# A vision transformer block on one Trainium2 core: expert routing inside the tail score tile, and another order of work on three engines

## The chip, the cores and the metric

The kernel runs on one core of a Trainium2 chip. The metric is the device time of one execution in microseconds (us), as the median of three runs: 2237.28 us (2236.91 to 2242.07). Engines are named as the profile names them: PE (matmul), DVE (vector), ACT (scalar), POOL (GpSimd) and SP (DMA issue). The times of single instructions below come from one profiled execution that took 2240.99 us.

## The reference

64 images are cut into patches, and each becomes a sequence of 198 tokens of 128 values. A layer of sparse attention follows (each query keeps only its 26 largest of 198 scores), and then a layer with 16 experts, in which each expert picks the 24 tokens with the largest affinity.

```python
attn = jnp.einsum('bhle,bhse->bhls', Q, K) / scale          # 8 heads, 198 x 198 scores each
topv, top_idx = jax.lax.top_k(attn, k)                      # k = int(5 * ln 198) = 26
sm = jax.nn.softmax(topv, axis=-1)
...
affinity = jax.nn.softmax(logits, axis=-1).transpose(0, 2, 1)   # (image, 16 experts, 198 tokens)
gating, index = jax.lax.top_k(affinity, k)                      # k = 24 tokens for each expert
x_in = jnp.take_along_axis(x[:, None, :, :], index[..., None], axis=2)
h = jax.nn.gelu(jnp.einsum('bekd,edh->bekh', x_in, w1) + b1[None, :, None, :])
x_e = jnp.einsum('bekh,ehd->bekd', h, w2) + b2[None, :, None, :]
...
out = out.at[jnp.arange(Bx)[:, None], idx_flat].add(vals_flat)
h = h + _L0_attn_ref(_layernorm(h, axis=-1), ...)
h = h + _L0_ffn_ref(_layernorm(h, axis=-1), ...)
```

## The kernel before

Images go through in 32 groups of two (G = 2), counted from 0. The attention scores of a group are 25 tiles of up to 128 rows (queries) by 198 columns (keys): for each image eight "full" tiles (one head, queries 0 to 127) and four "half" tiles (two heads, queries 128 to 191), and for both images together one "tail" tile with the last queries of all heads. In the kernel before, the tail tile is tile 0. It takes 8 queries of each head and image (TAILR = 8), which fills its 128 rows, although only 6 of the 8 are needed.

The work is a software pipeline written out by hand. Every engine runs through the same steps k, and in each step through the slots t = 0 to 24, one for each tile. In step k the tiles of group k - 1 are worked on; around them stand, by their lag, the stages of other groups: lag 0 embedding, layer norm and Q, K, V; lag 1 the tiles; lag 2 the end of attention (the product with V, the division by the softmax sums as OS times RI, the projection); lag 3 routing, gathering of tokens and the experts' first layer; lag 4 the second layer and the output. s.runs(n) says whether the group with lag n exists in this step. In the first steps and in the last three (the drain) some stages have nothing beside them.

What happens to a tile t:

- PE writes its scores into PSUM (pS, two banks, a pair of tiles in each; `score`, L1062 to L1071), a pair at a time in the slot of its first tile. It may do so once ACT has read the pair before the last.
- DVE works on pairs (the first unit has three tiles: 0, 1, 2). In four rounds it finds the eight largest values of a row (MAX8 in `found`, L686) and overwrites them with a mark (a load of the values and MATCH_REPLACE8 in `take`, L696). The two tiles alternate, so that no instruction needs the result of the one just ahead of it. `between` and `after` put small steps of other stages between the rounds.
- ACT makes the negative maxima (nmax, L997) and the exponentials (ex, L1005); in `others` it does its share of the other stages.
- POOL multiplies ex with the marks (prob, L624) in slot t + 2, behind its other work of that slot. There are five buffers of ex, left and prob (NB = 5).
- PE transposes prob in slot t + 4 (L1311), and ACT copies pairs of transposed tiles to PT.

Routing of a group (lag 3) before: in slot 4 POOL computes the affinities (L576), in slot 6 PE transposes them into PSUM (32 rows, for two images with 16 experts, by 198 tokens), in slot 5 of its own order ACT copies them to affT (L852), and in the units of tiles 7 to 10 DVE takes three rounds of MAX8 (L757), FIND_INDEX8 (L722) and, twice, MATCH_REPLACE8 (L724). A cast to float at the end of the unit of tiles 9 and 10 (L762) gives the indices free. In slot 11 POOL waits for them and makes spread (L585), then it does centre for the layer norm of the group with lag 0. In slot 12 it multiplies OS with RI (L566). Each of these stands ahead of the slot's prob.

PE's other work around the change: the embedding of the next group but one in 24 calls, spread over slots 2 to 8 by EMBED (a call is a step of the patch product or a position bias, and each float32 call shows as two matmuls in the profile); the experts' first layer in four blocks of four experts, two in slots 23 and 24 and two in slots 0 and 1 of the next step; each block of four experts shows as eight matmuls (L1086).

An engine works strictly in its own order. A wait at its head holds all that is behind it.

Of the kernel before, what the change touches and what calls it, by code (L numbers as in the profile page):

```python
# [15 lines left out]
def vit_block(nc, x, cls_tok, tok_W, tok_b, tok_token, tok_pos, Wq, bq, Wk, bk, Wv, bv, Wo, bo,  # L16
# [13 lines left out]
    LC = L // 2  # L30
# [41 lines left out]
    assert L == 198 and T == 25 and T % NB == 0 and G * H * TAILR == 128  # L72

    with ExitStack() as ctx:  # L74
# [41 lines left out]
        QMtail = sb2("QMtail", [D, G, H * TAILR])  # L116
# [14 lines left out]
        rwide = sb("rwide", [128, T - 1, E])  # L131
# [32 lines left out]
        affT = sb("affT", [G * NX, 3, L])  # L164
        route = sb("route", [G * NX, 2, CAP])
# [103 lines left out]
        affT_copied = sem("affT_copied")  # L269
        route_step = sem("route_step")  # L270
        routed = sem("routed")
        routeT_done = sem("routeT_done")
# [156 lines left out]
        def _(pool):  # L429
# [7 lines left out]
            for p in range(2):  # L437
                pool.memset(VP[p][:, :, :, :], 0.0)
                pool.memset(QM[p][:, :, :, :], 0.0).then_inc(zero_ready, 1)
# [87 lines left out]
            def body(s):  # L527
                for t in range(T):
                    if t == 19 and s.runs(0):
# [6 lines left out]
                        pool.tensor_tensor(QMtail[p][:, :, :].rearrange("p i (h r) -> p i h r", h=H),  # L536
# [10 lines left out]
                    if t == 7 and s.runs(2):  # L547

                        g = s.group(2)
                        if s.known() and g == 0:  # L550
# [4 lines left out]
                                           rinv[:, 0:1].rearrange("p (a b) -> p a b", b=1)  # L555
                                           .broadcast_to([128, G, L - 192]), ALU.mult).then_inc(tail_inv_made, 1)
                        pool.tensor_scalar(rwide[:, :, :],
                                           rinv[:, 1:T].rearrange("p (n a) -> p n a", a=1).broadcast_to([128, T - 1, E]),
                                           1.0, None, ALU.mult).then_inc(rwide_made, 1)
# [9 lines left out]
                    if t == 13 and s.runs(0):  # L569
                        refine(xn, rstd, var_exp, newton, xn_made, s.group(0))  # L570
                    if t == 4 and s.runs(3):
# [7 lines left out]
                                           .broadcast_to([LC, G, 2, NX]), ALU.mult).then_inc(aff_made, 1)  # L579
                    if t == 11 and s.runs(3):  # L580
# [5 lines left out]
                                           route[:, 0:1, :].broadcast_to([G * NX, NX, CAP]),  # L586
                                           own_exp[:, :].rearrange("p (e a) -> p e a", a=1)
                                           .broadcast_to([G * NX, NX, CAP]), ALU.mult).then_inc(spread_made, 1)
                    if t == 11 and s.runs(0):
                        g = s.group(0)  # L590
                        pool.wait_ge(h_copied, g + 1)
                        pool.wait_ge(xnT_done, past(g))
                        centre(Hs, xn, rstd, centred, g)
# [37 lines left out]
        def _(dve):  # L631
# [4 lines left out]
            def fold_and_split_biases():  # L636
# [21 lines left out]
                dve.tensor_reduce(own_row[:, :], ident[:, :].rearrange("p (i h r) -> p h i r", i=G, h=H),  # L658
# [5 lines left out]
                                  ident[:, :].rearrange("p (i h r) -> p i r h", i=G, h=H)[:, :, TAILR - (L - 192):TAILR, :],  # L664
# [10 lines left out]

            def found(q, r):
# [664 lines left out]
```

## Time and profile before

| | |
|---|---|
| median of three runs | 2237.28 us (2236.91 to 2242.07) |
| the profiled execution | 2240.99 us |
| its span, first to last instruction | 2239.1 us |
| busy: PE, DVE | 1943.1 us (87%), 2046.2 us (91%) |
| busy: ACT, POOL | 1171.2 us (52%), 1360.2 us (61%) |
| granted PE clock, mean | 0.870 of full speed |
| first MAX8 of a tile, last one | 53.98 us, 2131.67 us |

How to read it: the span has a start-up of 54 us before the first tile, 32 groups of tiles, and a drain of 107 us after the last. A granted clock of 1.00 is 2.4 GHz and 0.50 is 1.2 GHz; it has only these two levels. "Idle before" is the time that an engine stood just ahead of an instruction, with the instruction that released it; "issue" means that the profile shows nothing that it waited for. Some matmul records are missing from the trace.

### The profile page before, as it was taken

The page shows a single profiled execution, that of the slowest core. Times are in us where ns is not written, and L with a number is a line of the kernel's source. Part 1 is how long each engine was busy: PE and PEld are TensorE (multiplying, and loading weights), DVE is VectorE, ACT ScalarE, POOL GpSimd, SP SyncE. Part 2 cuts the span into 40 slices and gives each one's busy share as a digit, 9 for nine tenths or more (in the row PEclk, how much of TensorE's full clock was granted, in tenths as well). Part 3 has the DMA queues.
Part 4 walks back from the last instruction along what each step waited for, and adds up shares of the span by engine and source line. Part 5 has one row for each costly group of instructions (what it writes and reads, how often), then busy time and mean ns, then how long its engine had stood idle before and what let it go on. Part 6 is the DMA issues. An engine that isn't in the chain of part 4 may idle for free. (4 is left out here: it accounts for less than half of the span.)

```text
span 2239.1 us, 56659 instructions
## 1 busy us (share of the span) xinstructions
PE 1943.1 (87%) x13675; PEld 1624.3 (73%) x13675; DVE 2046.2 (91%) x10229; ACT 1171.2 (52%) x4012; POOL 1360.2 (61%) x2146
## 2 busy tenths in 40 slices
PE   3577899898989888999888898998989999888888
PEld 2455777777877777787777777777777777777677
DVE  1899999999999999999999999999999999999910
ACT  1344555555555555555555555555555555555532
POOL 3244666666666666666776666667566666766552
PEclk8677987999898889988898999998799898989765
DMA  9544224444332344443234444332444433340000
GB/s 136 73 55 58 39 38 55 62 62 52 53 49 42 53 62 62 55 54 47 42 52 62 62 61 52 46 52 39 62 62 60 53 46 44 47 62 13 5 4 8
DMA packets 152724, 113.92 MB, mean 51 GB/s; under 512 B 13562, under 2 KB 148072, under 8 KB 152392
## 3 DMA queue, kind: packets, MB, share of 16 engines
q1 hardware_dynamic: 152392, 110.30, 36.4%
q8 instruction: 111, 1.82, 0.4%
q14 instruction: 221, 1.81, 0.3%
HBM read 90.98 MB, written 6.49 MB: 44 GB/s over the span
## 5 line engine op out<-in xcount | busy, mean ns | idle before, releaser
L696 DVE MATCH_REPLACE8 left<-top,left 128x198 f32<-128x198 f32 x2400 | 816.0, 347 | 2.6 <-issue 2.5
L686 DVE MAX8 top<-left 128x8 f32<-128x198 f32 x2400 | 740.7, 350 | 2.4 <-issue 1.3
L624 POOL TENSOR_TENSOR prob<-left,ex 128x198 f32<-128x198 f32 x800 | 477.4, 606 | 410.4 <-DVE left L696 320.3
L1311 PE MATMUL pT<-ident,prob 128*99 128x128 f32 x1600 | 371.9, 319 | 91.5 <-POOL prob L624 91.2
L1005 ACT ACTIVATE ex<-pS,nmax 128x198 f32<-128x198 f32 x800 | 296.3, 423 | 202.7 <-DVE left L696 176.2
L1311 PEld LDWEIGHTS pT<-ident,prob 128*99 128x99 f32 x1600 | 245.5, 187 | 187.7 <-POOL prob L624 113.2
L997 ACT ACTIVATE nmax<-top 128x2 f32<-128x2 f32 (+1 forms) x384 | 78.9, 205 | 538.7 <-issue 509.4
L1024 PE MATMUL pA<-tokWT,X 126*99 126x128 f32 (+1 forms) x1280 | 291.4, 365 | 31.0 <-DMA X<-in_x_dram 31.0
L1062 PE MATMUL pS<-KT,QM 128*128 128x198 f32 x1024 | 255.7, 379 | 50.3 <-ACT ex L1005 50.3
L1024 PEld LDWEIGHTS pA<-tokWT,X 126*99 126x99 f32 (+1 forms) x1280 | 269.3, 282 | 31.8 <-DMA X<-in_x_dram 17.6
L686 DVE MAX8 top<-pS 128x8 f32<-128x198 f32 x800 | 249.0, 353 | 39.2 <-issue 38.7
L696 DVE MATCH_REPLACE8 left<-top,pS 128x198 f32<-128x198 f32 x800 | 275.5, 351 | 1.1 <-issue 0.8
L615 POOL TENSOR_SCALAR hotS<-tok_iota,slotv 96x198 f32<-96x198 f32 x256 | 265.1, 1037 | 0.0
L1062 PEld LDWEIGHTS pS<-KT,QM 128*128 128x128 f32 x1024 | 194.6, 222 | 65.0 <-ACT ex L1005 64.7
L599 POOL TENSOR_SCALAR hotG<-idxb,row_tok 99x384 f32<-99x384 f32 x128 | 157.7, 1242 | 69.7 <-ACT idxb L932 69.7
L833 ACT ACTIVATE PT<-pT 99x256 f32<-99x256 f32 x512 | 169.2, 389 | 56.2 <-PE pT L1311 56.2
L1264 PE MATMUL pD<-hotG,xn 99*128 99x384 f32 x256 | 124.3, 573 | 84.8 <-POOL hotG L599 84.7
L696 DVE MATCH_VALUE_LOAD left<-top,left 128x8 f32 x2400 | 179.5, 75 | 2.9 <-DVE top L686 1.9
L1086 PEld LDWEIGHTS pD<-XG,w1s 128*128 128x128 f32 x1024 | 176.0, 253 | 4.3 <-issue 3.6
L1086 PE MATMUL pD<-XG,w1s 128*128 128x48 f32 x1024 | 174.8, 328 | 0.0
L1264 PEld LDWEIGHTS pD<-hotG,xn 99*128 99x128 f32 x256 | 45.8, 211 | 135.9 <-POOL hotG L599 119.4
L1086 PEld LDWEIGHTS pD<-HID,w2s 128*128 128x128 f32 x1024 | 142.5, 210 | 0.4
(170 smaller groups left out, 3375.9 us busy)
## 6 DMA issues: line engine op xcount, KB each, us to landing
X<-in_x_dram SPq DMA_DIRECT2D x192, 150.1 KB
X<-in_x_dram SPq DMA_DIRECT2D x192, 149.3 KB
X<-in_x_dram SPq DMA_DIRECT2D x192, 148.5 KB
HR<-Hs SPq DMA_DIRECT2D x32, 198.0 KB
out_dram<-Y SPq DMA_DIRECT2D x32, 198.0 KB
QM<-QT SPq DMA_DIRECT2D x248, 24.8 KB, 1.9
PT<-in_L_tok_W_dram SPq DMA_DIRECT2D x1, 294.0 KB, 2.9
PT<-in_L_ffn_b_dram SPq DMA_DIRECT2D x6, 8.0 KB
```

Of the source, the lines that this page charges most:

```text
L599: pool.tensor_scalar(hotG[:, 2 * i + c, :], idxb[:, :], row_tok[:, c:c + 1], None, ALU.is_equal).then_inc(hotG_made, 1)
L615: pool.tensor_scalar(hotS[:, i, c, :], tok_iota[:, :], slotv[:, 0, i, c:c + 1], slotv[:, 1, i, c:c + 1], ALU.is_equal, ALU.mult).then_inc( ...
L624: pool.tensor_tensor(prob[:, q.buf, :], left[:, q.buf, :], ex[:, q.buf, :], ALU.mult) \
L686: dve.max(top[:, q.t, at:at + 8], src).then_inc(top_found[r], 1)
L696: dve.match_replace(left[:, q.buf, :], what, src, TAKEN).then_inc(taken[r], 1)
L833: ins = act.activation(dst[:, m.img, c, m.head - 1:m.head + 1, 0:128], src[:, :, c, :], ACT.Relu, scale=1.0 / TAKEN)
L1005: act.activation(ex[:, q.buf, :], pS[q.bank][:, q.cols], ACT.Exp, bias=nmax[:, q.t:q.t + 1]) \
L1024: ins = pe.matmul(dst, src, tokWT[0:kp, part, :], start=part == 0, stop=False)
L1062: pe.matmul(dst[:, 0:L], qm[:, q.img, q.head, 0:128], k[:, q.img, :], start=True, stop=True) \
L1086: ins = pe.matmul(pD[a][:, G * CAP * n:G * CAP * (n + 1)], w[:, e, :], rhs, start=False, stop=n == NX // 2 - 1)
L1264: ins = pe.matmul(pD[i][:, 0:SLOTS], xn2[s.parity(3)][:, 2 * i + c, :], hotG[:, 2 * i + c, :], start=c == 0, stop=c == 1)
L1311: ins = pe.transpose(pT[m.bank][0:LC, at:at + 128], prob[:, m.buf, LC * c:LC * c + LC], ident[:, :])
```

## The change

The tail tile moves from place 0 to place 8 of the 25, between the full and the half tiles of the first image. It now takes only the 6 needed queries of each head and image, in rows 32 to 127; rows 0 to 31 (ROUTE) are free. PE computes its scores with two accumulating matmuls over all 128 rows, whose stationary operand QMtail holds zeros for the first 32 columns and for the other image's rows. Then, in slot 7, PE transposes the affinities of the group with lag 3 into these 32 rows. The rounds of MAX8 and MATCH_REPLACE8 for tile 8 thus find the largest affinities too; for routing only FIND_INDEX8 remains, which stands directly behind tile 8's MAX8 in rounds 0 to 2 (`find`), and the cast in round 3 (`settle_routes`). The copy of the affinities by ACT is gone. For the last two groups, which have no tiles beside them, `route_alone` does all the steps.

The order of work: PE's expert block of slot 0 now stands ahead of the scores of tiles 1 and 2, and ahead of the wait for the last exponentials; EMBED starts in slot 3 in place of slot 2. POOL does centre ahead of spread in slot 11, and the product of OS and RI in slot 13 behind the layer norm's refine, no longer in slot 12. ACT does the squares of the layer norm in slot 9, no longer 11. With the tail tile elsewhere, the PT copies of tiles 0 and 8 are taken one tile at a time. The waits on the constant semaphore (`settle`) in `found` and `take` are gone.

```diff
-    TILES = [("tail", 0, 0)]
+    TILES = []
     for i in range(G):
         TILES += [("full", i, h) for h in range(H)]
+        TILES += [("tail", 0, 0)] if i == 0 else []
         TILES += [("half", i, h) for h in range(H // 2)]
+    TAIL = TILES.index(("tail", 0, 0))
...
-    TAILR = 64 // H
-    EMBED = (0, 0, 5, 5, 3, 3, 3, 3, 2)
+    TAILR = L - 192
+    TROWS = H * TAILR
+    ROUTE = slice(0, G * NX)
+    EMBED = (0, 0, 0, 6, 4, 4, 4, 4, 2)
...
-                    if t == 12 and s.runs(2):
-
-                        g = s.group(2)
-                        pool.wait_ge(ri_copied, g + 1)
-                        pool.wait_ge(os_copied, g + 1)
-                        pool.wait_ge(proj_done, past(g))
-                        pool.tensor_tensor(OS[:, :, :], OS[:, :, :], RI[:, :, :], ALU.mult).then_inc(o_made, 1)
...
                     if t == 11 and s.runs(0):
                         g = s.group(0)
                         pool.wait_ge(h_copied, g + 1)
                         pool.wait_ge(xnT_done, past(g))
                         centre(Hs, xn, rstd, centred, g)
+                    if t == 11 and s.runs(3):
+
+                        g = s.group(3)
+                        pool.wait_ge(routed, g + 1)
+                        pool.wait_ge(bc_done, past(G * g))
+                        pool.tensor_tensor(spread[:, :, :],
+                                           chosen[:, :].rearrange("p (a k) -> p a k", a=1)
...
+                    if t == 13 and s.runs(0):
+                        refine(xn, rstd, var_exp, newton, xn_made, s.group(0))
+                    if t == 13 and s.runs(2):
...
+                        pool.tensor_tensor(OS[:, :, :], OS[:, :, :], RI[:, :, :], ALU.mult).then_inc(o_made, 1)
...
+            def find(g, r, src):
+
+                if r == 0:
+                    dve.wait_ge(routed, g)
+                else:
+                    dve.wait_ge(route_step, 3 * g + r)
+                dve.max_index(idxu[:, 8 * r:8 * r + 8], top[ROUTE, TAIL, 8 * r:8 * r + 8], src) \
+                   .then_inc(route_step, 1)
+
+            def settle_routes(g):
+
+                dve.wait_ge(route_step, 3 * g + 3)
+                dve.wait_ge(spread_made, g)
+                dve.wait_ge(routeT_done, g)
+                dve.tensor_copy(chosen[:, :], idxu[:, :]).then_inc(routed, 1)
+
+            def route_alone(s):
+
+                g, q = s.group(3), s.tile(TAIL)
+                dve.wait_ge(affT_done, g + 1)
...
             def found(q, r):
 
-                settle(dve, q.n + 1 + q.t % 2, q.n + 1, q.n - NB + 1)
                 if r == 0:
                     dve.wait_ge(scored, q.n + 1 + q.t % 2)
                     dve.wait_ge(gathered, past(2 * q.group - (q.t < FIRST)))
+                    if q.t in (TAIL - 1, TAIL) and q.group >= 2:
+                        dve.wait_ge(affT_done, q.group - 1)
+                        dve.wait_ge(routeT_done, q.group - 2)
...
             def take(q, r):
 
-                settle(dve, q.n + 1, q.n - NB + 1)
                 dve.wait_ge(top_found[r], q.n + 1)
+                if q.t == TAIL and q.group >= 2 and r < 3:
+                    dve.wait_ge(route_step, 3 * (q.group - 2) + r + 1)
...
                         for q in tiles:
                             found(q, r)
+                        if TAIL in ts and tiles and s.runs(3):
+                            q = s.tile(TAIL)
+                            if r < 3:
+                                dve.wait_ge(top_found[r], q.n + 1)
+                                find(s.group(3), r, pS[q.bank][ROUTE, q.cols] if r == 0 else left[ROUTE, q.buf, :])
+                            else:
+                                settle_routes(s.group(3))
+                        elif TAIL in ts and r == 0 and s.runs(3):
+                            route_alone(s)
...
-                if t == 5 and s.runs(3):
-                    g = s.group(3)
-                    act.wait_ge(affT_done, g + 1)
-                    act.wait_ge(route_step, past(8 * g))
-                    act.activation(affT[:, 0, :], pO[0:G * NX, 0:L], ACT.Copy).then_inc(affT_copied, 1)
...
-                if t == 11 and s.runs(0):
+                if t == 9 and s.runs(0):
                     inv_std(xn, rstd, centred, squared, var_exp, s.group(0))
...
+                    pe.matmul(dst[:, 0:L], QMtail[q.gpar][:, 0:128], k[:, 0, :], start=True, stop=False)
+                    pe.matmul(dst[:, 0:L], QMtail[q.gpar][:, 128 - TROWS:256 - TROWS], k[:, 1, :],
+                              start=False, stop=True).then_inc(scored, 1)
+
+            def affinities(q, g):
+
+                pe.wait_ge(aff_made, g + 1)
+                for c in range(2):
+                    at = q.cols.start + LC * c
+                    ins = pe.transpose(pS[q.bank][ROUTE, at:at + LC], aff[:, c, :, :].rearrange("p i e -> p (i e)"),
+                                       ident[0:LC, 0:LC])
+                ins.then_inc(affT_done, 1)
...
                         if t:
                             score(s.tile(t + 1))
-                        else:
-                            pe.wait_ge(exp_made, past(q.n))
-                            score(s.tile(1))
-                            score(s.tile(2))
...
+                            if t == TAIL - 1 and s.runs(3):
+                                affinities(s.tile(TAIL), s.group(3))
...
+                    if t == 0 and s.runs(4):
+                        experts(0, 1, 0, XG, m1_done)
+                    if t == 0 and q.valid:
+                        pe.wait_ge(exp_made, past(q.n))
+                        score(s.tile(1))
+                        score(s.tile(2))
+                    if 3 <= t < len(EMBED) and s.runs(0) and s.group(0):
```

## Rows read from the trace of the kernel before

**Rows 1.** The page's first table: busy time, share, instructions.

```profile
PE 1943.1 (87%) x13675; PEld 1624.3 (73%) x13675; DVE 2046.2 (91%) x10229; ACT 1171.2 (52%) x4012; POOL 1360.2 (61%) x2146
```

**Rows 2.** Busy time in stretches: length, then engines, granted clock, DMA share, GB/s.

```profile
183.35:2068.41 1885.06, 1693.09 (x12297) 1420.76 (x12297) 1845.82 (x9252) 1048.95 (x3616) 1216.02 (x1911) 0.90 0.38 52
...
673.80:687.50 13.70, 13.13 (x49) 10.79 (x50) 10.78 (x55) 6.13 (x24) 9.01 (x16) 0.50 0.58 67
1025.40:1035.60 10.20, 10.17 (x46) 10.00 (x47) 10.20 (x53) 6.61 (x14) 4.18 (x6) 0.50 0.01 2
```

**Rows 3.** Timeline of DVE, start and length: routing beside tiles, and in the drain.

```profile
1048.99 0.34 DVE L757 MAX8 route<-affT 32x8 f32<-32x198 f32 x1
1049.26 0.60 DVE L686 MAX8 top<-left 128x8 f32<-128x198 f32 x2
1049.79 0.06 DVE L722 MATCH_VALUE_LOAD idxu<-route,affT 32x8 f32 x1
...
1050.13 0.06 DVE L724 MATCH_VALUE_LOAD affT<-route,affT 32x8 f32 x1
...
1050.45 0.07 DVE L696 MATCH_VALUE_LOAD left<-top,left 128x8 f32 x1
...
2140.55 0.35 DVE L757 MAX8 route<-affT 32x8 f32<-32x198 f32 x1 [0.91 <-ACT affT L852]
2141.00 0.08 DVE L722 MATCH_VALUE_LOAD idxu<-route,affT 32x8 f32 x1
```

**Rows 4.** List of waits: total us, how many, the longest.

```profile
POOL spread L585 <- DVE route L762: 169.3, 32, 5.7
...
DVE top L686 <- issue: 39.9, 36, 6.9
```

**Rows 5.** Timeline of DVE: the first MAX8 of some units, idle before in brackets.

```profile
68.91 0.64 DVE L686 MAX8 top<-pS 128x8 f32<-128x198 f32 x2 [6.93 <-issue]
...
685.58 0.64 DVE L686 MAX8 top<-pS 128x8 f32<-128x198 f32 x2 [2.73 <-issue]
...
1028.06 0.91 DVE L686 MAX8 top<-pS 128x8 f32<-128x198 f32 x3
...
1036.42 0.64 DVE L686 MAX8 top<-pS 128x8 f32<-128x198 f32 x2 [0.79 <-issue]
...
1046.57 0.63 DVE L686 MAX8 top<-pS 128x8 f32<-128x198 f32 x2
```

**Rows 6.** Timeline of PE: the start-up, then slots 0 to 7 of group 15.

```profile
65.02 2.48 PE L1024 MATMUL pA<-tokWT,X 126*99 126x128 f32 x10 [10.27 <-DMA X<-in_x_dram]
...
1025.43 1.69 PE L1062 MATMUL pS<-KT,QM 128*128 128x198 f32 x4 [1.38 <-ACT ex L1005]
...
1027.23 1.78 PE L1086 MATMUL pD<-XG,w1s 128*128 128x48 f32 x8
...
1032.78 2.34 PE L1024 MATMUL pA<-tokWT,X 126*99 126x128 f32 x10
...
1035.34 0.99 PE L1062 MATMUL pS<-KT,QM 128*128 128x198 f32 x4
...
1045.54 0.84 PE L1062 MATMUL pS<-KT,QM 128*128 128x198 f32 x4
```

**Rows 7.** Timeline of PE, slots 13 to 17 of group 9.

```profile
670.96 0.46 PE L1311 MATMUL pT<-ident,prob 128*99 128x128 f32 x2 [1.26 <-POOL prob L624]
...
674.37 0.75 PE L1311 MATMUL pT<-ident,prob 128*99 128x128 f32 x2 [1.86 <-POOL prob L624]
...
683.96 1.53 PE L1062 MATMUL pS<-KT,QM 128*128 128x198 f32 x4
```

**Rows 8.** Timeline of POOL, slots 11 and 12 of group 9.

```profile
668.19 0.82 POOL L585 TENSOR_TENSOR spread<-route,own_exp 32x384 bf16<-32x384 f32 x1 [5.54 <-DVE route L762]
...
670.30 0.60 POOL L624 TENSOR_TENSOR prob<-left,ex 128x198 f32<-128x198 f32 x1
...
673.71 0.60 POOL L624 TENSOR_TENSOR prob<-left,ex 128x198 f32<-128x198 f32 x1
```

More of the change, by code:

```diff
@@ L579, in body @@
                                            .broadcast_to([LC, G, 2, NX]), ALU.mult).then_inc(aff_made, 1)
+                    if t == 11 and s.runs(0):
+                        g = s.group(0)
+                        pool.wait_ge(h_copied, g + 1)
+                        pool.wait_ge(xnT_done, past(g))
+                        centre(Hs, xn, rstd, centred, g)
                     if t == 11 and s.runs(3):
@@ L674, in mask_first_queries @@
                        .then_inc(q_masked, 1)
+            def find(g, r, src):
[13 more added lines that the diff above has]
+                dve.wait_ge(affT_done, g + 1)
+                dve.wait_ge(gathered, 2 * NG - 1)
+                dve.wait_ge(prob_made, NT)
+                dve.wait_ge(routeT_done, g)
+                for r in range(3):
+                    src = pS[q.bank][ROUTE, q.cols] if r == 0 else left[ROUTE, q.buf, :]
+                    if r:
+                        dve.wait_ge(alone_step, 5 * (g + 2 - NG) + 2 * r)
+                    dve.max(top[ROUTE, TAIL, 8 * r:8 * r + 8], src).then_inc(alone_step, 1)
+                    dve.wait_ge(alone_step, 5 * (g + 2 - NG) + 2 * r + 1)
+                    find(g, r, src)
+                    if r < 2:
+                        dve.wait_ge(route_step, 3 * g + r + 1)
+                        dve.match_replace(left[ROUTE, q.buf, :], top[ROUTE, TAIL, 8 * r:8 * r + 8], src, TAKEN) \
+                           .then_inc(alone_step, 1)
+                settle_routes(g)
             def found(q, r):
-                settle(dve, q.n + 1 + q.t % 2, q.n + 1, q.n - NB + 1)
                 if r == 0:
@@ L830, in others @@
                     dst, src = PT[m.gpar][0:LC], pT[m.bank][0:LC, :].rearrange("p (t c r) -> p t c r", t=2, c=2)
-                    if m.kind == "full":
+                    if m.kind == "full" or m.kind == "tail":
+                        last = H - 1 if m.kind == "tail" else m.head
+                        first = last - 1 if m.kind == "full" and m.t else last
+                        sides = slice(0, last - first + 1)
                         for c in range(2):
-                            ins = act.activation(dst[:, m.img, c, m.head - 1:m.head + 1, 0:128], src[:, :, c, :],
+                            ins = act.activation(dst[:, m.img, c, first:last + 1, 0:128], src[:, sides, c, :],
                                                  ACT.Relu, scale=1.0 / TAKEN)
-                    elif m.kind == "half":
+                    if m.kind == "half":
                         for c in range(2):
@@ L1218, in body @@
                         ins.then_inc(logit_done, 1)
-                    if t == 6 and s.runs(3):
-                        g = s.group(3)
-                        pe.wait_ge(aff_made, g + 1)
-                        pe.wait_ge(lsh_made, g + 1)
-                        for c in range(2):
-                            ins = pe.transpose(pO[0:G * NX, LC * c:LC * c + LC],
-                                               aff[:, c, :, :].rearrange("p i e -> p (i e)"), ident[0:LC, 0:LC])
-                        ins.then_inc(affT_done, 1)
                     if t == 13 and s.runs(3):
@@ L1267, in body @@
                             ins.then_inc(xg_done, 1)
-                    late = t < 2
+                    late = t == 1
                     if (late and s.runs(4)) or (t >= 23 and s.runs(3)):
-                        g, a, part = s.group(4 if late else 3), int(late), (t + 1) % 2 if not late else t
+                        g, a, part = s.group(4 if late else 3), int(late), 1 if late else (t + 1) % 2
                         if not late and part == 0:
```

90 lines of the change are left out of this document (32 added, 58 removed).

## The prediction

> **What bounds the kernel now.** I read the page's first table first. DVE is busy 91% of the span, PE 87%, ACT 52%, POOL 61% [rows 1]. An average hides the two ends, so I next read busy time in stretches. From the start of group 2's tiles to the start of group 31's, 29 groups in 1885.06 us, DVE is busy 1845.82 us [rows 2]: 98%, and only 39.2 us idle. One group takes 65.0 us, 63.65 us of it busy. In that middle part time can be won in two ways: fewer instructions on DVE, or fewer of those 39 us.
>
> The busy times of the table of lines count overlapping instructions twice. The price of one more DVE instruction in a full queue is the distance from its start to the next start, not its own length. The routing's MAX8 lasts 0.34 us, but the next one starts 0.27 us later (1048.99 to 1049.26); a value load with its FIND_INDEX8 takes 0.34 us of queue (1049.79 to 1050.13), a value load with its MATCH_REPLACE8 0.32 us (1050.13 to 1050.45) [rows 3].
>
> The list of waits names DVE's idle time: 39.9 us in 36 waits ahead of the first MAX8 of a tile pair, the longest 6.93 us in the start-up [rows 4, 5]. Following the timeline of DVE group by group, I find the rest in two places, never both in one group. In 21 groups DVE stands before tiles 3 and 4, for 0.52 to 1.13 us, 17.4 us together (1036.42 is one). In six groups it stands before tiles 17 and 18, for 1.58 to 3.00 us, 13.4 us together (685.58 is one) [rows 5]. Each ends just after PE has written the pair's scores. The profile calls it "issue", but the score matmuls of tiles 3 and 4 run from 1035.34 to 1036.33 and DVE starts at 1036.42 [rows 5, 6]. So PE, with 10% of idle time, is the second bound, at these two places.
>
> PE is late there because of its clock and its order. From 1025.40 to 1035.60 the granted clock is 0.50, the 1.2 GHz level, and PE is busy all the time [rows 2]; it fell there after PE had waited 1.38 us for ACT's ex ahead of the scores of tiles 1 and 2 [rows 6]. In the six other groups it fell later: 673.80 to 687.50 at 0.50 [rows 2], after waits of 1.26 and 1.86 us for prob [rows 7]. Those come from POOL: in slot 11 it waits 5.54 us for DVE's last routing step, so prob of tile 9 comes at 670.30 and that of tile 10, behind the product with RI in slot 12, at 673.71 [rows 8]. In all groups POOL loses 169.3 us to that wait [rows 4].
>
> **The change, part by part.**
>
> *Routing in the tail tile.* Per routed group DVE loses three MAX8 and two value load and MATCH_REPLACE8 pairs: 3 x 0.27 + 2 x 0.32 = 1.45 us. The three FIND_INDEX8 and the cast stay. This holds for 30 of 32 groups; the last two have no tiles beside them and are routed alone, in the old number of steps.
>
> What comes back: FIND_INDEX8 now stands straight behind the MAX8 whose result it loads. No such pair is in the full queue before; the nearest row is the drain, where a routing MAX8 starts at 2140.55 and the load that needs it at 2141.00 [rows 3]. That is 0.45 against 0.27 us, a bubble of 0.18 us, three times: 0.54 us. The lower bound is no bubble (43.5 us saved in all), the upper one twice as many, since tile 8's load also waits for the find (0.37 us per group, 11 us saved). I take the drain row itself, as it is the same pair: 0.91 us x 30 = 27.3 us. Tile 7's load and replace stand between find and tile 8's load, 0.6 us, and cover the second dependence; without that cover it would be 0.18 us more each time.
> The Trainium skill, "VectorE: DVE Perf Modes", section "The DRAIN you can't avoid", says that a semaphore between chained Vector operations costs nothing extra, as the pipe is emptied anyway. By it there would be no bubble, and the saving would be 1.45 x 30 = 43.5 us; the two spacings in [rows 3] speak against it for these instructions.
>
> The new waits on DVE: tiles 7 and 8 wait for the affinities in PSUM. Behind that wait stand all DVE work and, through top, ACT's nmax and ex. PE already transposed the affinities before these scores, and now does so right behind them, so the sum of its work up to there is unchanged. In group 15 the scores of tiles 7 and 8 end at 1046.38 and DVE starts them at 1046.57 [rows 5, 6]: 0.19 us of margin, the tightest left. It grows by the 1.38 us that PE no longer waits in slot 0 and by one embedding less (18 ahead of slot 7, not 19; 0.2 us), and shrinks by the 0.79 us that DVE comes sooner: about 1.0 us. I cost it at nothing. ACT loses its copy of affT and gains two short PT copies: even. The waits on the constant semaphore that leave found and take issue beside running instructions: nothing.
>
> *PE's order.* One of the four expert blocks (eight matmuls, 1.78 us at the low clock [rows 6]) moves ahead of the scores of tiles 1 and 2, into the 1.38 us wait. At the high clock it about fills it. Slot 2's five embeddings (ten matmuls, 2.34 us at the low clock [rows 6]) go to slots 3 to 7. So the scores of tiles 3 and 4 come 1.4 + 2.3 = 3.7 us sooner, against stalls of at most 1.13 us: minus 17.4 us. If PE's slot 0 ran at the low clock the moved block would outlast the wait by 0.9 us, and the scores of tiles 1 and 2 would come later by that; DVE starts tile 0 at 1028.06 [rows 5], and they ended at 1027.1 (1025.43 + 1.69 [rows 6]), so that too is just covered.
>
> *POOL's and ACT's order.* The indices are now there at the end of tiles 7 and 8, one pair sooner (4.8 us), so POOL's wait of 5.5 us goes; the product with RI moves behind slot 12's prob. prob of tile 9 can start when DVE leaves the pair, at 668.2 and not 670.3, and that of tile 10 some 5 us sooner. PE's waits of 1.26 and 1.86 us go [rows 7]; they are more than the stall of 2.73 us that followed. Minus 13.4 us. ACT takes its squares in slot 9: it may stand some 0.5 us for centre, and behind it waits nmax of the next pair, which is not due before DVE has found that pair's first maxima. What is late next: hotG in slots 17 to 20, which does not reach DVE now.
>
> *Start-up.* PE now writes the scores of tiles 3 and 4 before it waits for X of group 1, which lands at 65.02 [rows 6]. DVE works on them instead of standing till 68.91 [rows 5]. The stall moves to tiles 5 and 6: from 65.02 PE needs ten embeddings (0.5 us each at the low clock: 2.48 us for ten matmuls, which are five), then tile 0's transposes and the scores, to about 71.2, where before DVE came to tiles 5 and 6 at 73.7. Minus 2.5 us. The drain keeps its order: nothing.
>
> **Sum.** The profiled execution took 2240.99 us (span 2239.1). Minus 27.3, 17.4, 13.4 and 2.5 is minus 60.6: 2180.4. It stands 3.7 us above the median, so 2176.7 in medians. I leave 3 us for stalls that come up elsewhere (a tenth of a microsecond per group): 2180.
>
> **Rivals.**
> 1. The stalls only move (chance 0.17). DVE asks for scores 3% sooner, and what PE gains by the new order it can lose to a fall of the clock elsewhere. For it: the two stalls exclude each other, so the clock falls somewhere in every group. Against it: both falls followed waits that the change removes. Time: 2237.3 - 27.3 - 2.5 = 2207.5.
> 2. No bubble behind MAX8 (0.10): 16.2 us less than the sum, 2161. Against it stands the drain row. The rule of the Trainium skill, "VectorE: DVE Perf Modes", named above gives this time.
> 3. Slower (0.04). PE, now at the high clock at the group's start, waits more in slots 9 to 14, its clock falls there in every group, and every group stalls before tiles 17 and 18 as the worst one does, 3.00 us. 30 x 3.00 - 30.8 = +59.2; 2207.5 + 59.2 = 2266.7. It decides from 2.0 us per group (30 x 2.0 = 30.8 + 29.8). For it: the six groups with a fast start all have this stall. Against it: the POOL waits that came before it are gone.
> 4. The same with about 2 us per group (0.04): within 0.3% of before.
>
> **How the numbers follow.** Forecast 0.65, rivals 0.17, 0.10, 0.04, 0.04. The range goes from below rival 2 (2158) to above rival 1 (2210) and leaves out 3 and 4 and some error of the rest. A measurement of this kernel tells apart about 0.3%: faster 0.92, within 0.04, slower 0.04.
>
> **What would show it.** In the new profile 210 routing instructions fewer on DVE (90 MAX8, 60 MATCH_REPLACE8 and their 60 loads), FIND_INDEX8 still 96; a value load 0.45 us behind its MAX8; DVE busy 62.2 us per group, and a group in 62.9 to 63.2 us; no stall at tiles 3 or 17; POOL's wait for the indices gone; the granted clock of the middle above 0.90. It is wrong if PE's waits turn up at tiles 5, 7 or 19, or if the clock falls in the middle of every group.

## The result and the profile after

The changed kernel takes 2154.26 us (median of 4 runs, 2149.22 to 2154.44) against 2237.10 of the kernel before (2235.59 to 2242.07): 0.9621 of it, with a 95% interval from 0.960 to 0.9641. That is 82.8 us less, where I had forecast 57; the time lies 4 us below my range. The profiled execution took 2154.44 us, its span is 86.4 us shorter than before. In the runs below all ratios go by fast executions; one of e9's six took 8063.88 us and is left out of its ratio.

The page's first table after the change:

```profile
PE 1903.5 (88%) x13675; PEld 1588.6 (74%) x13675; DVE 2001.5 (93%) x10019; ACT 1162.8 (54%) x4044; POOL 1361.3 (63%) x2148
```

DVE runs 210 instructions fewer than in [rows 1], as foreseen. The same 29 groups as in [rows 2], from the start of group 2's tiles to the start of group 31's:

```profile
179.24:1985.22 1805.98, 1649.93 (x12293) 1381.93 (x12293) 1802.69 (x9049) 1040.33 (x3645) 1216.48 (x1911) 0.92 0.40 54
```

They take 79.1 us less. DVE's busy time fell by 43.1 us, 1.49 per group (I had 1.45), and its idle time from 39.2 to 3.3 us. A group takes 62.27 us, not the 62.9 to 63.2 I had named. Two lines of the table of groups, three of the list of waits and one of DVE's timeline show what became of the stalls:

```profile
L741 DVE MATCH_REPLACE8 left<-top,left 128x198 f32<-128x198 f32 x2400 | 805.1, 337 | 0.2 <-issue 0.2
...
L730 DVE MAX8 top<-pS 128x8 f32<-128x198 f32 x800 | 245.6, 344 | 6.7 <-PE pS L1087 6.6
```

```profile
PE pS L1087 <- ACT ex L1030: 67.6, 61, 4.2
...
PE pT L1346 <- POOL prob L630: 33.0, 54, 2.2
...
POOL spread L586 <- DVE chosen L696: 4.1, 2, 3.6
```

```profile
70.55 0.64 DVE L730 MAX8 top<-pS 128x8 f32<-128x198 f32 x2 [5.57 <-PE pS L1087]
```

The same wait of PE for ex, before:

```profile
PE pS L1062 <- ACT ex L1005: 50.3, 35, 4.3
```

POOL's wait for the indices, 169.3 us in [rows 4], is 4.1. DVE's stall ahead of the first MAX8 of a pair is 6.7 us in all, and most of that is the start-up (5.57 us at 70.55). No stall of over 0.15 us ahead of a pair is left in groups 1 to 31. PE still waits for ex, most of it before the scores of tiles 1 and 2, and longer than before (67.6 us, not 50.3). Its clock still falls there, in 24 of the 29 groups, and it falls again while DVE works on tiles 15 to 18, also in 24 groups. But the scores come in time: DVE does not stand.

The timeline of DVE at the routing, round 0 of tiles 7 and 8 (start, length):

```profile
1006.10 0.62 DVE L730 MAX8 top<-pS 128x8 f32<-128x198 f32 x2
1006.75 0.08 DVE L688 MATCH_VALUE_LOAD idxu<-top,pS 32x8 f32 x1
1006.83 0.35 DVE L688 FIND_INDEX8 idxu<-top,pS 32x8 uint32<-32x198 f32 x1
1007.11 0.06 DVE L741 MATCH_VALUE_LOAD left<-top,pS 128x8 f32 x1
```

The second MAX8 starts at 1006.38 (1006.10 + 0.62 less its own 0.34). The load that needs it starts 0.37 us later, where without a dependence it is 0.27. The bubble is there, but it is 0.10 us, and with the load's 0.02 more of length 0.12, where I took 0.18.

### The profile page after: what moved, and what is told of

Read it like the earlier page. It is cut to its first block, busy times and chain, and to the rows that moved or that the text cites. A ratio compares the mean times of both kernels' runs of the same rounds, so it can differ in the third digit from the quotient of the medians.

```text
span 2152.7 us, 51649 instructions
## 1 busy us (share of the span) xinstructions
PE 1903.5 (88%) x13675; PEld 1588.6 (74%) x13675; DVE 2001.5 (93%) x10019; ACT 1162.8 (54%) x4044; POOL 1361.3 (63%) x2148
## 4 chain that ended last, share of the span: by engine, by line
DVE 83%; issue 8%; PE 4%; POOL 1%; SPq 1%; DMA 1%; DVEq 1%; ACT 0%; POOLq 0%
DVE left L741 45%; DVE top L730 35%; DVE idxu L688 2%; PE pD L1119 1%; SPq L375 1%; DMA X<-in_x_dram 1%; POOL prob L630 1%; PE pD L1334 1%; DVE rinv L770 0%; PE pA L1049 0%; POOL hotG L605 0%; DVEq L722 0%; PE pO L1220 0%; PE pD L1321 0%; DVEq L738 0%
## 5 line engine op out<-in xcount | busy, mean ns | idle before, releaser
L741 DVE MATCH_REPLACE8 left<-top,left 128x198 f32<-128x198 f32 x2400 | 805.1, 337 | 0.2 <-issue 0.2
L730 DVE MAX8 top<-left 128x8 f32<-128x198 f32 x2400 | 729.8, 341 | 0.0
L1346 PE MATMUL pT<-ident,prob 128*99 128x128 f32 x1600 | 356.8, 310 | 33.3 <-POOL prob L630 33.0
L1022 ACT ACTIVATE nmax<-top 128x2 f32<-128x2 f32 (+1 forms) x384 | 79.1, 206 | 561.5 <-issue 483.7
L1087 PE MATMUL pS<-KT,QM 128*128 128x198 f32 x1024 | 267.9, 387 | 68.4 <-ACT ex L1030 67.6
L1049 PE MATMUL pA<-tokWT,X 126*99 126x128 f32 (+1 forms) x1280 | 282.2, 366 | 27.5 <-DMA X<-in_x_dram 27.5
L1299 PE MATMUL pD<-hotG,xn 99*128 99x384 f32 x256 | 142.2, 648 | 77.1 <-POOL hotG L605 77.0
L864 ACT ACTIVATE PT<-pT 99x256 f32<-99x256 f32 (+1 forms) x576 | 177.3, 368 | 29.9 <-PE pT L1346 28.7
L741 DVE MATCH_VALUE_LOAD left<-top,left 128x8 f32 x2400 | 157.5, 66 | 0.1
L1119 PEld LDWEIGHTS pD<-XG,w1s 128*128 128x128 f32 x1024 | 144.3, 213 | 2.2 <-issue 0.2
L1119 PE MATMUL pD<-XG,w1s 128*128 128x48 f32 x1024 | 145.7, 290 | 0.0
```

What stands on the lines that cost most here:

```text
L730: dve.max(top[:, q.t, at:at + 8], src).then_inc(top_found[r], 1)
L741: dve.match_replace(left[:, q.buf, :], what, src, TAKEN).then_inc(taken[r], 1)
L864: ins = act.activation(dst[:, m.img, c, first:last + 1, 0:128], src[:, sides, c, :], ACT.Relu, scale=1.0 / TAKEN)
L1049: ins = pe.matmul(dst, src, tokWT[0:kp, part, :], start=part == 0, stop=False)
L1087: pe.matmul(dst[:, 0:L], qm[:, q.img, q.head, 0:128], k[:, q.img, :], start=True, stop=True) \
L1119: ins = pe.matmul(pD[a][:, G * CAP * n:G * CAP * (n + 1)], w[:, e, :], rhs, start=False, stop=n == NX // 2 - 1)
```

## The experiments

Ratios are to the kernel before, on the same chip; its medians there were 2239.8 (e1 to e4), 2239.0 (e5 to e8) and 2238.0 (e9 to e12). "Middle" is the length of groups 2 to 30 in the profiled execution: 1885.06 before, 1805.98 after. Besides the windows I read DVE's queue in order, with its entries that are no work (waits on semaphores) counted: 16956 entries before, 11974 after. A line "..." in a diff marks lines that are left out.

**The waits on the constant semaphore.** In the trace of before there is something that I had passed over. Four places of DVE's timeline:

```profile
1007.74 0.34 DVE L696 MATCH_REPLACE8 left<-top,left 128x198 f32<-128x198 f32 x1
1008.22 0.09 DVE L696 MATCH_VALUE_LOAD left<-top,left 128x8 f32 x1
...
1023.57 0.07 DVE L696 MATCH_VALUE_LOAD left<-top,pS 128x8 f32 x1
1023.84 0.36 DVE L696 MATCH_REPLACE8 left<-top,pS 128x198 f32<-128x198 f32 x1 [0.20 <-issue]
...
1039.63 0.35 DVE L696 MATCH_REPLACE8 left<-top,left 128x198 f32<-128x198 f32 x1
1040.05 0.09 DVE L696 MATCH_VALUE_LOAD left<-top,left 128x8 f32 x1
...
1055.34 0.07 DVE L696 MATCH_VALUE_LOAD left<-top,left 128x8 f32 x1
1055.57 0.36 DVE L696 MATCH_REPLACE8 left<-top,left 128x198 f32<-128x198 f32 x1 [0.16 <-issue]
```

A load follows a MATCH_REPLACE8 after 0.27 us elsewhere, here after 0.48 and 0.42; a MATCH_REPLACE8 follows its load after 0.07, here after 0.27 and 0.23. The four places are about 16 us apart. Counted in entries of DVE's queue they lie exactly 128 apart; I call such a place a crossing. The middle of the trace of before has 69 crossings that cost over 0.05 us (52 at exactly this entry, 17 at the next one), some 13 us together, start to start: 12.4 us in the one spacing at the crossing, and the rest in the spacings beside it. In the trace of after it has two.

e1:

```diff
 def found(q, r):
-    settle(dve, q.n + 1 + q.t % 2, q.n + 1, q.n - NB + 1)
 def take(q, r):
-    settle(dve, q.n + 1, q.n - NB + 1)
```

> The kernel before without the waits on the constant semaphore in found and take on DVE; nothing else changes. Theory (entries): the small gaps of DVE in the trace of before, 0.05 to 0.27 us at every 128th instruction, 12.8 us in the middle part without the large stalls, come from the number of entries in DVE's queue, and about 4800 of these are such waits. Without them the gaps go and the time falls by 8 to 15 us, to about 2222 to 2229. Rival 1 (free): a wait on a semaphore that is long met costs nothing, and the small gaps have another cause: within 2 us of before, the gaps stay. Rival 2 (absorbed): the small gaps go, but the stalls before tiles 3 and 4 and before tiles 17 and 18 grow by as much, as PE sets their end: within 4 us of before, with longer stalls.

Measured: 2235.28, ratio 0.9979 (0.9969 to 0.9989). No crossing costs over 0.05 us any more. In the profiled execution the middle is 9.8 us shorter: the stalls before tiles 3 and 4 grew from 17.4 us to 22.6 (20 groups), those before tiles 17 and 18 fell from 13.4 to 10.3 (five groups). That execution (2230.40 us) was 4.9 us below the median of its twelve, and by the medians 4 to 5 us are left of the whole. It is rival 2 in part: the gaps are gone, and part of what that gave went into waiting for PE; how much of it in the median execution, no trace shows.

e5 puts the two waits into the changed kernel, e9 only the second:

```diff
 def found(q, r):
+    settle(dve, q.n + 1 + q.t % 2, q.n + 1, q.n - NB + 1)
 def take(q, r):
+    settle(dve, q.n + 1, q.n - NB + 1)
```

> The changed kernel with the waits on the constant semaphore put back into found and take on DVE, nothing else. Theory (entries): the gaps at every 128th instruction are back, some 50 to 70 of 0.05 to 0.27 us: slower than the changed kernel by 8 to 15 us, 2162 to 2169. Rival (free): within 2 us of 2154.

Measured: 2170.02, ratio 0.9683 (0.9667 to 0.9698): 14 to 16 us slower than the changed kernel. The middle of e5 in the view of windows (columns as in [rows 2]):

```profile
183.60:2004.95 1821.35, 1662.80 (x12306) 1395.74 (x12306) 1808.60 (x9049) 1037.95 (x3645) 1213.47 (x1911) 0.92 0.40 54
```

> The changed kernel with the waits on the constant semaphore put back into take alone, not into found: part of the dose of the run with both, which cost 16 us (15.4 us in groups 2 to 30 of its trace) for 4770 more entries in DVE's queue. Theory 1 (each entry costs): the cost goes with the number of entries that come back, 3.2 ns each: for a third to a half of them 5 to 8 us, 2159 to 2162. Theory 2 (threshold): as long as DVE's queue is not short of entries at its blocks of 128, nothing is lost: within 2 us of 2154, and no gaps at multiples of 128.

The middle of e9:

```profile
181.71:1996.24 1814.53, 1655.01 (x12307) 1390.71 (x12306) 1805.76 (x9050) 1039.26 (x3645) 1216.48 (x1911) 0.92 0.39 54
```

e9 took 2164.94, ratio 0.9673 (0.966 to 0.9685). Its middle is 8.55 us longer than that of after, e5's 15.4. Both run the same 9049 instructions in the middle as the kernel after, so each spacing can be set against its twin. Nearly the whole difference lies at the crossings, with one spacing on either side: 15.3 us of e5's 15.4 (83 crossings over 0.05 us), and in e9 8.8 us against 8.55 (44). With 2370 entries more that is 3.6 ns each, with 4770 it is 3.2. The threshold of theory 2 does not lie above these.

e10 has each of them twice:

```diff
 def found(q, r):
+    settle(dve, q.n + 1 + q.t % 2, q.n + 1, q.n - NB + 1)
+    settle(dve, q.n + 1 + q.t % 2, q.n + 1, q.n - NB + 1)
 def take(q, r):
+    settle(dve, q.n + 1, q.n - NB + 1)
+    settle(dve, q.n + 1, q.n - NB + 1)
```

> The changed kernel with two waits on the constant semaphore in each found and each take: twice the dose, some 9500 to 11000 entries more than in the changed kernel. Theory 1 (each entry costs, 3.2 ns): 30 to 36 us more than 2154, 2184 to 2190. Theory 2 (threshold): more than proportional, as each block of 128 entries is now used up in about 12 us and every crossing costs: 2195 or more. Rival (free once one is there): 2170, as with one.

Its middle:

```profile
182.49:2020.22 1837.73, 1669.91 (x12305) 1399.30 (x12305) 1820.61 (x9050) 1035.26 (x3645) 1213.38 (x1911) 0.91 0.39 53
```

Measured: 2192.03, ratio 0.9795 (0.9782 to 0.9808), between the two theories. Only 6400 entries came (I had 9500 and more), so 31.7 us are 5.0 ns each, more than in proportion. All 106 spacings that are over 0.05 us too long, also the longest of 0.3 us and more, lie within three entries behind a crossing, and give 21.2 us; with the spacings around them it is some 23.5 us. The other 8 us are spread over the rest of the queue in pieces too small to place.

**The orders alone.** e2 is the kernel before with PE's order of the change:

```diff
-EMBED = (0, 0, 5, 5, 3, 3, 3, 3, 2)
+EMBED = (0, 0, 0, 6, 4, 4, 4, 4, 2)
...
-else:
-    pe.wait_ge(exp_made, past(q.n))
-    score(s.tile(1))
-    score(s.tile(2))
...
+if t == 0 and s.runs(4):
+    experts(0, 1, 0, XG, m1_done)
+if t == 0 and q.valid:
+    pe.wait_ge(exp_made, past(q.n))
+    score(s.tile(1))
+    score(s.tile(2))
-if 2 <= t < len(EMBED) and s.runs(0) and s.group(0):
+if 3 <= t < len(EMBED) and s.runs(0) and s.group(0):
...
-late = t < 2
+late = t == 1
...
```

> The kernel before with PE's new order alone (one expert block ahead of the scores of tiles 1 and 2, no embedding in slot 2). Theory: the stalls before tiles 3 and 4 in 21 groups go (17.4 us) and the start-up gives 2.5 us: about 2217. Rival (moved): PE has as much work as before and its clock falls elsewhere; stalls before tiles 7 and 8 or 17 and 18 take their place in those groups: 2230 or more, at most 7 us gained.

Measured: 2230.67, ratio 0.9959 (0.9939 to 0.998), 9 us. The stalls before tiles 3 and 4 are gone in groups 2 to 30, and those before tiles 17 and 18 grew from 6 groups and 13.4 us to 11 groups and 24.4 us. One of them, in the timelines of PE and DVE and in windows:

```profile
476.28 0.74 PE L1312 MATMUL pT<-ident,prob 128*99 128x128 f32 x2 [1.86 <-POOL prob L624]
...
485.86 1.53 PE L1062 MATMUL pS<-KT,QM 128*128 128x198 f32 x4
```

```profile
487.49 0.64 DVE L686 MAX8 top<-pS 128x8 f32<-128x198 f32 x2 [3.03 <-issue]
```

```profile
440.00:470.00 30.00, 28.11 (x236) 24.73 (x236) 29.72 (x153) 16.24 (x48) 15.18 (x24) 0.89 0.30 38
472.00:478.00 6.00, 4.08 (x26) 3.66 (x25) 6.00 (x31) 4.84 (x21) 3.75 (x10) 0.81 0.99 109
478.00:488.00 10.00, 10.00 (x42) 8.05 (x41) 6.97 (x35) 3.62 (x16) 5.74 (x8) 0.50 0.71 84
```

PE waited 1.86 us for prob, its granted clock went to the 1.2 GHz level, and the scores of tiles 17 and 18 came late. The rival was right on the move: as long as POOL's part stands, a good part of the stall goes to where PE waits next.

e3 is the kernel before with the new order of POOL and ACT. In POOL's slot 11 centre moves ahead of spread (left out of the lines here), the product with RI moves, and so do ACT's squares:

```diff
-if t == 12 and s.runs(2):
+if t == 13 and s.runs(2):
     ...
     pool.tensor_tensor(OS[:, :, :], OS[:, :, :], RI[:, :, :], ALU.mult).then_inc(o_made, 1)
...
-if t == 11 and s.runs(0):
+if t == 9 and s.runs(0):
     inv_std(xn, rstd, centred, squared, var_exp, s.group(0))
```

> The kernel before with the new order of GpSimd and ACT alone (centre ahead of spread, the product with RI in slot 13, the squares in slot 9). GpSimd still waits for the routing in slot 11. Theory: centre gets out of the shadow of that wait and prob of tile 10 no longer stands behind the product: part of the 13.4 us of stalls before tiles 17 and 18 goes, between 5 and 13 us: 2224 to 2232. Rival 1: the wait for the last routing step is what delays prob, and the order does nothing as long as it stands: within 3 us of before. Rival 2: centre now sits in front of spread and prob of tile 9 and makes them later by its length: slower by up to 6 us.

Measured: 2230.69, ratio 0.9962 (0.9947 to 0.9977), 8 to 9 us. In the profiled execution the stalls before tiles 17 and 18 are gone, though POOL still waits 131.1 us for the indices. The list of waits, and PE's wait for prob in the kernel before:

```profile
POOL spread L581 <- DVE route L762: 131.1, 32, 5.5
...
PE pT L1311 <- POOL prob L624: 31.1, 34, 2.6
```

```profile
PE pT L1311 <- POOL prob L624: 91.2, 78, 3.2
```

PE's wait for prob went from 91.2 us to 31.1. So it was not POOL's wait by itself that made these stalls, but the wait together with what stood behind it ahead of prob, centre and the product with RI (that ACT's squares had no part in it was not tried apart). Before tiles 3 and 4, 18 groups still stand, 14.5 us. This execution took 2224.20 us, the shortest of the six and 6.5 below their median, so some of the stalls may be left in the others.

e7 is the changed kernel with the old order of POOL and ACT:

```diff
-if t == 13 and s.runs(2):
+if t == 12 and s.runs(2):
     ...
     pool.tensor_tensor(OS[:, :, :], OS[:, :, :], RI[:, :, :], ALU.mult).then_inc(o_made, 1)
...
-if t == 9 and s.runs(0):
+if t == 11 and s.runs(0):
     inv_std(xn, rstd, centred, squared, var_exp, s.group(0))
```

> The changed kernel with the old order of GpSimd and ACT (spread ahead of centre, the product with RI in slot 12, the squares in slot 11). The indices are still there a pair sooner, so GpSimd has no wait for them. Theory: that wait was the cause of the stalls before tiles 17 and 18, and the order alone is worth little: within 4 us of 2154. Rival: the product in slot 12 holds prob of tile 10 back, PE waits for it and its clock falls; stalls before tiles 17 and 18 come up in some groups: 6 to 15 us more.

Measured: 2153.18, ratio 0.9618 (0.9601 to 0.9635), and a middle of 1806.45: no difference. With the indices there in time the stalls go without the new order; by the trace of e3 they go with the new order too, without the indices in time.

e6 is the changed kernel with PE's old order:

```diff
-EMBED = (0, 0, 0, 6, 4, 4, 4, 4, 2)
+EMBED = (0, 0, 5, 5, 3, 3, 3, 3, 2)
...
-if t == 0 and s.runs(4):
-    experts(0, 1, 0, XG, m1_done)
...
-if 3 <= t < len(EMBED) and s.runs(0) and s.group(0):
+if 2 <= t < len(EMBED) and s.runs(0) and s.group(0):
...
-late = t == 1
+late = t < 2
...
```

> The changed kernel with PE's old order (all expert blocks behind the scores, embeddings from slot 2 on). Theory: the stalls before tiles 3 and 4 are back, and larger than before, as DVE needs about 2.5 us less for a group: 21 to 29 groups of 0.5 to 2 us: 15 to 45 us more, about 2180, plus 2.5 us at the start. Rival (not needed): with POOL's wait gone PE starts each group with more of a lead, and the old order costs under 5 us: 2159.

Measured: 2175.32, ratio 0.9709 (0.9695 to 0.9723), some 20 us slower than the changed kernel. Its DVE timeline in one group:

```profile
506.44 0.64 DVE L730 MAX8 top<-pS 128x8 f32<-128x198 f32 x2 [1.21 <-PE pS L1087]
...
517.00 0.64 DVE L730 MAX8 top<-pS 128x8 f32<-128x198 f32 x2 [0.48 <-PE pS L1104]
```

It stands before tiles 3 and 4 in 13 groups (11.2 us) and then before tiles 7 and 8 in 14 (7.4 us), which are the waits for the affinities. The margin there that I had worked out is real only with the new order.

**The routing.** e4 is the changed kernel with the edits of e5, e6 and e7 together, which leaves the routing; e11 is the kernel before with those of e1, e2 and e3, which is everything but the routing.

> The changed kernel with the waits on the constant semaphore back in found and take, and with the old orders of PE, GpSimd and ACT: the routing in the tail tile alone. Theory (sum): 1.45 us less of instructions per group, and bubbles behind MAX8 of 0.12 us (as the trace of after shows them), three per group: 30 x 1.09 = 33 us less, about 2204, if the stalls stay as they are. As prob no longer waits for the routing, part of the 13.4 us before tiles 17 and 18 may go as well: down to 2192. Rival (PE bound): in the groups with a stall before tiles 3 and 4, DVE only comes sooner to the same scores and the stalls grow by 1.1 us in 21 groups: 23 us of it are lost, about 2227.

Measured: 2203.27, ratio 0.9835 (0.9821 to 0.985), 37 us. In its middle the stalls before tiles 17 and 18 fell from six to one, those before tiles 3 and 4 from 17.4 us in 21 groups to 13.4 us in 17, and 6.1 us before tiles 7 and 8 are new (stalls over 0.3 us are counted).

> The kernel before with everything of the change but the routing: no waits on the constant semaphore in found and take, PE's new order, the new order of GpSimd and ACT. The routing is at its old place, in full. Theory (sum): against the changed kernel it lacks the routing's part, 0.95 us per group by the run of the routing alone (28 us), and GpSimd still waits for the last index: 2182 if no stall comes back. Rival (stalls stay with the old routing): DVE stands before tiles 17 and 18 in some groups, as with PE's order alone, where these stalls grew to 24 us: 2195 to 2206.

Measured: 2188.61, ratio 0.9776 (0.9763 to 0.9788), 6.6 us above the 2182 of the sum, and no stall at all in the middle:

```profile
180.30:2017.27 1836.97, 1677.12 (x12307) 1391.67 (x12307) 1836.97 (x9252) 1035.56 (x3616) 1215.51 (x1911) 0.91 0.39 53
```

DVE is busy without a break, 63.34 us per group. That gives the routing without anything else: 63.34 - 62.27 = 1.07 us per group, 1.45 less 0.37 for the three bubbles.

**Can the bubble go?** e8 moves each find behind tile 7's MATCH_REPLACE8, and tile 8 writes what is left to buffers of its own.

```diff
+step = sb("step", [128, 2, L])
...
+def source(q, r):
+    if r == 0:
+        return pS[q.bank][:, q.cols]
+    return step[:, r - 1, :] if q.t == TAIL and r < 3 else left[:, q.buf, :]
...
 def take(q, r):
...
-    if q.t == TAIL and q.group >= 2 and r < 3:
-        dve.wait_ge(route_step, 3 * (q.group - 2) + r + 1)
+    dst = step[:, r, :] if q.t == TAIL and r < 2 else left[:, q.buf, :]
...
 for q in tiles:
+    if q.t == TAIL and s.runs(3) and r < 3:
+        dve.wait_ge(top_found[r], q.n + 1)
+        find(s.group(3), r, source(q, r)[ROUTE])
     take(q, r)
```

> The changed kernel with each FIND_INDEX8 of the routing behind tile 7's MATCH_REPLACE8 instead of straight behind tile 8's MAX8, and with two more buffers for what tile 8 leaves after its first two rounds, so that its MATCH_REPLACE8 needs no wait for the find. Same instructions, same work. Theory (bubble): the three bubbles of 0.12 us per group go: 30 x 0.37 = 11 us less, about 2143. Rival 1: the distance is that of the value load behind any MAX8, not of the dependence: no change, 2154. Rival 2: the dependence of the load on a MAX8 two instructions back costs part of it still: 4 to 8 us less.

Measured: 2140.84, ratio 0.9561 (0.9544 to 0.9578), about 13 us faster than the changed kernel: the fastest version here. Round 0 in its timeline:

```profile
1000.00 0.62 DVE L737 MAX8 top<-pS 128x8 f32<-128x198 f32 x2
1000.55 0.06 DVE L747 MATCH_VALUE_LOAD left<-top,pS 128x8 f32 x1
1000.61 0.34 DVE L747 MATCH_REPLACE8 left<-top,pS 128x198 f32<-128x198 f32 x1
1000.88 0.07 DVE L689 MATCH_VALUE_LOAD idxu<-top,pS 32x8 f32 x1
```

```profile
177.98:1973.26 1795.28, 1650.54 (x12304) 1390.30 (x12303) 1794.88 (x9049) 1042.16 (x3645) 1213.55 (x1911) 0.92 0.40 54
```

The load behind the second MAX8 comes after 0.27 us. A group takes 61.91 us, 0.37 less: three times 0.12. Against e11 it is 1.43 less, the 1.45 of the instructions that I had counted.

My forecast had weighed the Trainium skill, "VectorE: DVE Perf Modes", section "The DRAIN you can't avoid", by which a semaphore between chained Vector operations costs nothing extra. What that section measured is a chain of eight tensor_copy. For a value load straight behind the MAX8 that it needs, the rows here differ (0.37 us against 0.27, and 11 us back in 29 groups when they are set apart), and the measurement decides.

e12 leaves out 640 more waits of e8, those of found for the gather where it has nothing new to wait for:

```diff
-dve.wait_ge(gathered, past(2 * q.group - (q.t < FIRST)))
+if q.t in (0, 1, 2, FIRST, FIRST + 1):
+    dve.wait_ge(gathered, past(2 * q.group - (q.t < FIRST)))
```

> The kernel of the run with the finds apart (2140.8 us), and found waits for the gather only at tiles 0 to 2, 13 and 14, where its value changes, no longer at the 20 others: 600 entries or so fewer in DVE's queue. Theory 1 (each entry costs, 3.2 ns): 2 us less than 2140.8, seen in the period of a group in the trace (61.91 us there) as 0.06 us less. Theory 2 (threshold): nothing, the period stays within 0.02 us of 61.91.

Measured: 2145.32, ratio 0.9586 (0.9573 to 0.9598), which overlaps e8's interval. The period is 61.89 us against 61.91, so theory 2 holds at this end: once no crossing costs anything, fewer waits gain nothing.

## Why the prediction was wrong in its size

The direction held, and so did most of the steps; one term was put at nothing and was not nothing, the bubble was sized too large, and one wait that was to go stayed. Step by step, span against span: 60.6 us in the sum, 86.4 measured.

- **"The waits on the constant semaphore that leave found and take issue beside running instructions: nothing."** This is the step that failed. The crossings that they bring were worth some 13 us in the middle of the trace of before, and the waits cost 15.4 us when put back into the changed kernel (e5). I had split the 39.2 us of DVE's idle time [rows 2] into the two kinds of stall, 30.8 us, and left the other 8.4 us unnamed; these were the crossings, and start to start they cost more than their idle time shows, since the overlap of about 0.07 us with the instruction before is lost as well.
- **Bubble.** Taken as 0.18 us, measured 0.12: three per group, 5 us in all. The drain row [rows 3] that I took had waits on the constant semaphore between the two instructions. In the drain of after there are none, and the same pair is 0.40 us apart, no longer 0.45; that these waits were the 0.05 was not tried by itself:

```profile
2056.20 0.36 DVE L709 MAX8 top<-pS 32x8 f32<-32x198 f32 x1 [1.11 <-PE pS L1104]
2056.60 0.08 DVE L688 MATCH_VALUE_LOAD idxu<-top,pS 32x8 f32 x1
```

- **Routing instructions.** 1.45 us per group, measured 1.43 (e11 against e8). Right.
- **Stalls before tiles 3, 4, 17 and 18.** 30.8 us, all gone. With the lost overlap they were 33 us. But PE's order alone gives 9 us in all (e2) and not the 17.4 us of its term, as part of the stall moves; and that POOL's wait was the cause at tiles 17 and 18 was right in part: without the wait they go but for one group (e4), and with the wait but another order they go too in the trace of e3. As both parts are in the change, the sum held. The rival "the stalls only move" is what each part does alone.
- **"The 1.38 us that PE no longer waits in slot 0"**, and in rival 1 "both falls followed waits that the change removes". Wrong for this wait: PE's wait for ex grew from 50.3 us to 67.6, and the clock still falls behind it. The moved expert block and the embeddings out of slot 2 keep the scores early enough all the same (e6 puts them back, and 20 us are lost). One sign that I had named for being wrong, a clock that falls in the middle of every group, came up in 24 of 29 groups without a stall behind it; the granted clock of the middle is 0.92, above the 0.90 that I had named.
- **Start-up and drain.** Outside the middle 7.3 us, where I had 2.5 for the start and one group's routing. 4.1 us of it lie ahead of the middle; there the first tile began 1.5 us sooner, which no part of the sum had and which varies between the runs (51.9 to 57.2 us). The stall moved to tiles 5 and 6 as foreseen (70.55, forecast 71.2).
- **Allowance.** The 3 us for new stalls were not needed: none came up.

The differences add up: the crossings with the lost overlap of the stalls 17.3 (48.1 between before and e11, less 30.8), the bubble 4.6 in 29 groups, the ends 3.9, together 25.8 us, and 60.6 + 25.8 = 86.4. Of the 17.3, some 13 are the crossings and 2 the overlap as read from the trace of before; the last 2 us are not placed.

The parts alone give 4.7 (e1), 9 (e2), 8.5 (e3) and 37 us (e4), 59 together, and 83 at once. Taken out of the whole they are worth 14 (e5), 20 (e6), 0 (e7) and 35 (e11). Where DVE waits for PE in part of the groups, part of what DVE saves is given to that wait, and only once both stalls are gone does a saving on DVE count in full.

## What to carry to other kernels

Account for all idle time of the engine that sets the pace, the gaps of a tenth of a microsecond too, and look whether they come at a fixed number of queue entries: waits that are always met take entries, and on an engine that is busy 98% of the time they cost 15 us here, more than the edit of e8 gave. When two stalls exclude each other, fix both before judging either, and read the worth of a part by taking it out of the whole. Set a value load one instruction away from the MAX8 that it needs.

## What the hardware showed that I had not expected

DVE's instructions seem to come in blocks of 128. The DMA table of the page has a queue for instructions; packets, megabytes and share, for before, e5, after and e1, in that order:

```profile
q14 instruction: 221, 1.81, 0.3%
```

```profile
q14 instruction: 220, 1.80, 0.4%
```

```profile
q14 instruction: 183, 1.50, 0.3%
```

```profile
q14 instruction: 184, 1.51, 0.3%
```

A packet of this queue is 8192 bytes (1.81 MB in 221), and 4800 entries fewer on DVE (e1) make 37 packets fewer: 130 entries each. The Trainium skill, "Trainium Architecture — The Big Picture", section "The software stack", gives 64 bytes for an instruction, with which the trace agrees (8192 / 128). It also tells of the streams being brought in when the program is loaded; the trace shows such packets all through the run.

A crossing from one block to the next costs next to nothing where a block lasts 21.4 us on the mean (after, e8, e11: two hits or none), and 0.18 us on the mean in 69 of 120 places where it lasts 15.7 us (before). e9, with 14344 entries, has blocks of 17.9 us and lies between with 44 of 101. Waits just behind the border are not enough: with two or more of them among the six entries there, none of 127 crossings cost over 0.05 us in after, e1, e8 and e11 together, but 69 of 115 in before and 83 of 117 in e5. That speaks for the time in which a block is used up. How the packets' arrival makes the gap was not tried, and so stays open.
